# Rounding activations through an int32 buffer in place of adding and subtracting a large constant

## The chip, the cores and the metric

One Trainium2 chip, all 8 of its cores. Each core runs the same program on its own batch element (one sequence of 4096 positions with 1024 channels) and the cores exchange nothing. The metric is the device time of the slowest core, in microseconds (us).

## What is computed

Two layers, each with an attention part and a feed-forward part, all pre-normalized with a residual. The change touches only the last part, a feed-forward part with ternary weights whose input is quantized per position to 8 bits:

```python
act_scale = 127.0 / jnp.maximum(jnp.max(jnp.abs(x), axis=-1, keepdims=True), 1e-05)
x_dq = jnp.clip(jnp.round(x * act_scale), -128.0, 127.0) / act_scale
return jnp.einsum('bsi,oi->bso', x_dq, w) + bias
...
x = x + _L0_attn_ref(_layernorm(x, axis=-1), ...)
x = x + _L0_ffn_ref(_layernorm(x, axis=-1), ...)
x = x + _L1_attn_ref(_layernorm(x, axis=-1), ...)
x = x + _L1_ffn_ref(_layernorm(x, axis=-1), L1_ffn_packed_weight, L1_ffn_weight_scale, L1_ffn_bias)
```

## The kernel before

One launch runs four phases one behind the other, with a barrier on all engines between them (`Plan.barrier`): phase 1 the first attention, phase 2 the first feed-forward part, phase 3 the banded attention, phase 4 the quantized feed-forward part (`emit_p4`). Activations pass between phases through DRAM tensors (SCR in the profile), laid out channels by positions.

There is no scheduler. Every operation is appended to the list of its engine in the order in which the Python code calls for it (`Plan.emit`, L47 to L68), and each engine works its list off in that order. VectorE (DVE in the profile), ScalarE (ACT) and GpSimd each have one semaphore that every instruction of the engine raises, and `emit` adds to each instruction a wait for the value that its own engine reached just before it. So on VectorE every instruction waits for the end of the one ahead of it, besides the waits that its call names.

Phase 4 first unpacks the ternary weights into `wt`. Then it goes over 8 tiles `tc` of 512 positions. The tile stands in `x3col` as 8 blocks of 128 channels by 512 positions, one of two buffers, loaded by a DMA from the SP queue and stored at the end by a DMA from the GpSimd queue. For each tile:

- `emit_stats` and `emit_apply` do the layer norm: casts and squares, sums on TensorE with a column of ones, Ln and Exp for the root on ScalarE, then 16 passes on VectorE (L122) that write `xn3`.
- 32 transposes on TensorE (L86) into two alternating PSUM banks `Tf`, each emptied by a copy on VectorE (L127), bring positions onto the partitions: `xtm` holds four quarters `ti` of 128 positions by 1024 channels.
- The quantization of each quarter, all on VectorE but for two steps. `vmax` (L133) finds the largest absolute value of each position (`mcol`), two small passes (L105) bound it and divide it by 127 (`invcol`), ScalarE forms 1/invcol as Exp(-Ln(invcol)) (`ascol`, L96), and three passes over 128x1024 f32 values (L108, called at L1008 to L1011) quantize in place. Adding MAGIC = 12582912.0 (1.5 x 2^23) in f32 leaves no bits below one, so adding it and subtracting it again rounds to a whole number:

```python
p.ts(tmi, tmi, ascol[:], MAGIC, ALU.mult, ALU.add,
     waits=[(sc, as_sc)], inc=ve)
p.ts(tmi, tmi, MAGIC, -128.0, ALU.subtract, ALU.max, inc=ve)
p.ts(tmi, tmi, 127.0, invcol[:], ALU.min, ALU.mult, inc=ve)
```

- 32 transposes back, again through the two banks `Tf`. The transposes of a quarter wait for its last pass (`qdone[ti]`). The copies that empty the banks (L127, into `qfm`, bf16) stand on VectorE behind all four quarters, since the loops are written one behind the other.
- The projection: 8 output blocks of 8 matmuls each (L76), which wait for the last copy into `qfm` (`q_ready`), with the scale and residual on VectorE (L116) and the bias on ScalarE (L96).

A line number in the profile is that of the helper that issues the operation: `ts` with two operations is L108, with one L105; `vcopy` is L127, `vmax` L133. The profile writes `p_xtm` for the buffer `p4_xtm`, and so on.

Of the kernel before, what the change touches and what calls it, by code (L numbers as in the profile page):

```python
# [8 lines left out]
I32 = mybir.dt.int32  # L9
AF = mybir.ActivationFunctionType  # L10
ALU = mybir.AluOpType
# [6 lines left out]
MAGIC = 12582912.0  # L18
# [155 lines left out]
class Builder:  # L174
# [722 lines left out]
    def emit_p4(self):  # L897
        nc, p, d = self.nc, self.plan, self.d
        gd, sc, ve, pe = self.gd, self.sc, self.ve, self.pe
# [4 lines left out]
        sb = lambda name, shape, dt: es4.enter_context(nc.sbuf_tensor(name, shape, dt))  # L904
# [12 lines left out]
        for ot in range(NDC):  # L917
# [8 lines left out]
            for j in range(4):  # L926
# [3 lines left out]
                else:  # L930
                    p.ts(ei[:], buf[:], 2 * j, None, ALU.logical_shift_right,
                         inc=ve)
# [18 lines left out]
        xtm = sb("p4_xtm", [128, T], F32)  # L951
        qfm = sb("p4_qfm", [128, T], BF16)
        xb16 = [sb(f"p4_xb16{i}", [128, 512], BF16) for i in range(2)]
        sqb16 = [sb(f"p4_sqb16{i}", [128, 512], BF16) for i in range(2)]
        mcol = sb("p4_mcol", [128, 1], F32)
        mcol2 = sb("p4_mcol2", [128, 1], F32)
        ascol = sb("p4_ascol", [128, 1], F32)
        invcol = sb("p4_invcol", [128, 1], F32)
# [13 lines left out]
        for tc in range(8):  # L972
            x3col = x3col2[tc % 2]
            lds = [self.lxA, self.lxB][tc % 2]
            w = [store_done[tc - 2]] if tc - 2 in store_done else []
            if tc == 0:
                w += [(ve, wt_ready), (pe, wt_pe)]
            p.dma("sync", x3col.ap().rearrange("p (c j) -> p c j", c=NDC),
                  src_r[:, :, tc * 512:(tc + 1) * 512], waits=w, inc=lds)
            nld = lds.n  # L980
            bc = self.emit_stats(
                lambda i, b=x3col: b[:, i * 512:(i + 1) * 512], 512, NDC,
                ab, bb, [(lds, nld)],
                war_bank=[(ve, apply_done)], cast_bufs=(xb16, sqb16))
            apply_done = self.emit_apply(
                lambda dc, b=x3col: b[:, dc * 512:(dc + 1) * 512],
                lambda dc: xn3[:, dc * 512:(dc + 1) * 512],
                512, NDC, ab, bb, bc)
            for ti in range(4):
                for dc in range(NDC):  # L990
                    p.trans(Tf[dc % 2],
                            xn3[:, dc * 512 + ti * 128: dc * 512 + (ti + 1) * 128],
                            self.ident_f32[:],
                            waits=[(ve, apply_done), (ve, tf_war[dc % 2])], inc=pe)
                    p.vcopy(xtm[:, ti * 1024 + dc * 128: ti * 1024 + (dc + 1) * 128],
                            Tf[dc % 2], waits=[(pe, pe.n)], inc=ve)
                    tf_war[dc % 2] = ve.n
            qdone = {}
            for ti in range(4):
                tmi = xtm[:, ti * 1024:(ti + 1) * 1024]  # L1000
                p.vmax(mcol[:], tmi, True, inc=ve)
                p.ts(mcol[:], mcol[:], 1e-5, None, ALU.max, inc=ve)
                p.ts(invcol[:], mcol[:], 1.0 / 127.0, None, ALU.mult, inc=ve)
                inv_ve = ve.n
                p.act(mcol2[:], invcol[:], AF.Ln, waits=[(ve, inv_ve)], inc=sc)
                p.act(ascol[:], mcol2[:], AF.Exp, scale=-1.0, inc=sc)
                as_sc = sc.n
                p.ts(tmi, tmi, ascol[:], MAGIC, ALU.mult, ALU.add,  # L1008
                     waits=[(sc, as_sc)], inc=ve)
                p.ts(tmi, tmi, MAGIC, -128.0, ALU.subtract, ALU.max, inc=ve)  # L1010
                p.ts(tmi, tmi, 127.0, invcol[:], ALU.min, ALU.mult, inc=ve)  # L1011
                qdone[ti] = ve.n
            for ti in range(4):
                for dc in range(NDC):
                    p.trans(Tf[dc % 2],
                            xtm[:, ti * 1024 + dc * 128: ti * 1024 + (dc + 1) * 128],
                            self.ident_f32[:],
                            waits=[(ve, qdone[ti]), (ve, tf_war[dc % 2])], inc=pe)
                    p.vcopy(qfm[:, dc * 512 + ti * 128: dc * 512 + (ti + 1) * 128],
                            Tf[dc % 2], waits=[(pe, pe.n)], inc=ve)  # L1020
                    tf_war[dc % 2] = ve.n
            q_ready = ve.n
            for ot in range(NDC):
                ybk = yb[ot % 2]
                pot = ot - 2 if ot >= 2 else (6 + ot if tc > 0 else None)
                war = [(sc, epi_done[pot])] if pot in epi_done else []
                if ot == 0 and tc == 0:
                    war.append((ve, self.p6_setup_war))
                for ic in range(NDC):
                    p.mm(ybk, wt[:, ic * D + ot * 128: ic * D + (ot + 1) * 128],  # L1030
                         qfm[:, ic * 512:(ic + 1) * 512], ic == 0, ic == NDC - 1,
                         waits=[(ve, q_ready), (ve, wt_ready)] +
                         (war if ic == 0 else []),
                         inc=pe if ic == NDC - 1 else None)
                y_done = pe.n
                tm = self.sq[ot % 2][:, 0:512]
                wts = [(pe, y_done)] + war
                p.stt(tm, ybk, self.ws_col[:], x3col[:, ot * 512:(ot + 1) * 512],
                      ALU.mult, ALU.add, waits=wts, inc=ve)
                p.act(x3col[:, ot * 512:(ot + 1) * 512], tm, AF.Identity,  # L1040
                      bias=self.bias1_sb[:, ot:ot + 1], waits=[(ve, ve.n)], inc=sc)
                epi_done[ot] = sc.n
            self.sq_ve_war = ve.n
            self.sq_war = 0
            last_sc = sc.n
            gds = [gd, self.gdB][tc % 2]
            p.dma("gpsimd", dst_w[:, :, tc * 512:(tc + 1) * 512],
                  x3col.ap().rearrange("p (c j) -> p c j", c=NDC),
                  waits=[(sc, last_sc)], inc=gds)
            store_done[tc] = (gds, gds.n)  # L1050
# [75 lines left out]
```

How the kernel before makes its waits and increments, by code:

```python
            def section(e, _ops=ops):  # L161
                for fn, wl, inc, by in _ops:
                    for s, v in wl:
                        e.wait_ge(s.h, v)
                    if fn is None:
                        continue
                    ins = fn(e)
                    if inc is not None:
                        ins.then_inc(inc.h, by)
```

## Time and profile before

| what | us |
|---|---|
| median of the timed runs (two: 6372.62 and 6379.12) | 6375.87 |
| the profiled execution, its own time | 6415.04 |
| span of the slowest core of that execution (core 6), first to last instruction | 6413.5 |
| spans of the other cores | 6363.4 to 6398.5 |
| phase 4 from its first tile on, within that span | 5590 to 6413.5 |

The profile is one execution on the slowest core. Busy time of an engine counts its instructions; TensorE (PE) is the matmul engine, PEld its weight loads. The granted clock of TensorE is given as a share of 2.4 GHz. An idle time is put down to what ended last before the engine went on ("<-").

### The profile page before, as it was taken

How to read it: one execution, taken by the hardware profiler on the slowest of the kernel's cores; microseconds unless marked ns; L12 is line 12 of the kernel's file. 1: busy time of each engine (PE TensorE's matmuls, PEld its weight loads, DVE VectorE, ACT ScalarE, POOL GpSimd, SP SyncE). 2: the span in 40 equal slices, each digit the busy share in tenths (PEclk: the TensorE clock that was granted, in tenths of full speed). 3: DMA queues.
4: the chain of work that ended last, by engine and by line, in shares of the span. 5: the costliest groups of instructions: out<-in, count | busy, mean ns of one | idle time of the engine just before them, and what ended most of it. 6: DMA issues, size and time to landing. Idle time of an engine off the chain costs nothing.

```text
span 6413.5 us, 50375 instructions; the slowest of 8 cores (6363.4 to 6413.5 us)
## 1 busy us (share of the span) xinstructions
PE 3798.6 (59%) x14770; PEld 1409.0 (22%) x14770; DVE 2041.3 (32%) x4506; ACT 1743.1 (27%) x1790; POOL 54.9 (1%) x94
## 2 busy tenths in 40 slices
PE   3375665755757631888888886555555455255545
PEld 0011111211111110333333332222222222022212
DVE  5513222132231211122222211233334433455555
ACT  2174554734646441111111110111111111001111
POOL 0000000000000000000000000000000000000000
PEclk6576666656656565999998988667766666556556
DMA  2100000000000034100011112000000000101010
GB/s 79 40 1 27 27 0 27 1 27 27 1 27 27 0 116 149 40 27 27 33 34 40 40 40 97 32 27 27 27 27 27 27 14 11 36 27 53 27 53 27
DMA packets 73466, 222.43 MB, mean 35 GB/s; under 512 B 5618, under 2 KB 6642, under 8 KB 70130
## 3 DMA queue, kind: packets, MB, share of 16 engines
q1 hardware_dynamic: 58482, 152.09, 7.3%
q0 software_dynamic: 14720, 67.11, 2.7%
q8 instruction: 129, 2.11, 0.1%
q14 instruction: 135, 1.11, 0.1%
HBM read 152.08 MB, written 67.11 MB: 34 GB/s over the span
## 4 chain that ended last, share of the span: by engine, by line
PE 48%; DVE 25%; ACT 11%; issue 9%; DMA 5%; DVEq 2%; ACTq 0%; SPq 0%; POOL 0%; POOLq 0%
PE pW L76 31%; PE p L76 10%; ACT p_ate L96 5%; ACT p_ato L96 5%; DVE sqb L122 4%; PE pW L86 4%; DVE p_xn L122 3%; PE p L86 2%; DVEq L164 2%; DMA p_x1col<-SCR 1%; DVE p_ate L122 1%; DVE p_ato L122 1%; DVE p_osb L127 1%; DVE p_vc L127 1%; DVE p_vtmp L105 1%
## 5 line engine op out<-in xcount | busy, mean ns | idle before, releaser
L76 PE MATMUL pW<-p_xn,p_kc 64*128 64x512 bf16 x2304 | 705.5, 508 | 281.0 <-ACT p_ate L96 138.1
L96 ACT ACTIVATE p_ate<-pW 128x1536 bf16<-128x1536 f32 (+2 forms) x408 | 560.9, 1375 | 855.7 <-PE pW L76 837.5
L96 ACT ACTIVATE p_ato<-pW 128x1536 bf16<-128x1536 f32 (+2 forms) x408 | 560.9, 1375 | 41.6 <-PE pW L76 7.5
L76 PE MATMUL p<-p_ate,p_vc 128*64 128x512 bf16 x1152 | 478.0, 548 | 135.4 <-DVE p_ato L122 135.1
L79 PE MATMUL p<-p_ato,p_vc 128*64 128x512 bf16 x1152 | 483.9, 547 | 10.9 <-ACT p_ato L96 10.5
L76 PE MATMUL pW<-p_xn,p_wg 128*128 128x512 bf16 x1536 | 384.4, 396 | 103.5 <-DVE p_xn L122 103.5
L122 DVE TENSOR_TENSOR p_x1c<-p_xc,p 64x512 f32<-64x512 f32 x128 | 87.7, 686 | 1074.7 <-PE p L79 1066.0
L76 PE MATMUL pW<-p_xn,p_wq 128*128 128x512 bf16 x1536 | 366.4, 406 | 103.4 <-DVE p_xn L122 103.4
L76 PE MATMUL p<-p_h,p_wd 128*128 128x512 bf16 x1536 | 348.6, 384 | 69.3 <-DVE p_xres L122 61.2
L76 PE MATMUL pW<-p_xn,p_wu 128*128 128x512 bf16 x1536 | 375.0, 388 | 0.0
L76 PEld LDWEIGHTS pW<-p_xn,p_kc 64*128 64x128 bf16 x2304 | 161.5, 106 | 802.8 <-issue 767.5
L86 PE MATMUL pW<-ident_f,p_vtmp 128*128 128x128 f32 x256 | 114.4, 447 | 374.5 <-DVE p_vtmp L105 374.5
L122 DVE TENSOR_TENSOR p_h<-p_h,pW 128x512 bf16<-128x512 bf16 x192 | 132.1, 688 | 573.3 <-PE pW L76 532.2
L96 ACT ACTIVATE p_h<-pW 128x512 bf16<-128x512 f32 x192 | 114.6, 597 | 535.7 <-PE pW L76 535.6
L127 DVE CAST p_vtm<-p 128x128 bf16<-128x128 f32 x256 | 74.6, 291 | 567.6 <-PE p L86 567.6
L76 PEld LDWEIGHTS pW<-p_xn,p_wq 128*128 128x128 bf16 x1536 | 157.5, 103 | 321.0 <-issue 197.2
L76 PEld LDWEIGHTS p<-p_ate,p_vc 128*64 128x64 bf16 x1152 | 126.7, 138 | 458.4 <-issue 446.4
L76 PEld LDWEIGHTS pW<-p_xn,p_wg 128*128 128x128 bf16 x1536 | 154.3, 101 | 309.5 <-issue 157.9
L86 PE MATMUL pW<-ident_f,p_xtm 128*128 128x128 f32 x256 | 107.5, 446 | 190.9 <-DVE p_qfm L127 142.4
L76 PEld LDWEIGHTS p<-p_h,p_wd 128*128 128x128 bf16 x1536 | 147.2, 98 | 270.7 <-issue 120.1
L86 PE MATMUL p<-ident_f,p_v 128*128 128x128 f32 x256 | 109.2, 427 | 161.6 <-DVE p_vtm L127 153.7
L76 PE MATMUL pW<-p_x1col,ones_col 128*1 128x512 f32 x128 | 68.9, 621 | 228.1 <-DMA p_x1col<-SCR 228.1
(121 smaller groups left out, 3983.5 us busy)
## 6 DMA issues: line engine op xcount, KB each, us to landing
p_xcol<-XIN SPq DMA_DIRECT2D x8, 2048.0 KB, 11.4
p_xc<-XIN SPq DMA_DIRECT2D x8, 2048.0 KB, 11.0
SCR<-p_x1c POOLq DMA_DIRECT2D x8, 2048.0 KB, 12.8
p_x1col<-SCR SPq DMA_DIRECT2D x8, 2048.0 KB, 10.9
p_xres<-SCR SPq DMA_DIRECT2D x64, 256.0 KB, 2.8
SCR<-p_xres POOLq DMA_DIRECT2D x64, 256.0 KB, 2.5
p_x2col<-SCR SPq DMA_DIRECT2D x8, 2048.0 KB, 9.0
SCR<-p_x2col POOLq DMA_DIRECT2D x8, 2048.0 KB, 7.6
```

The source lines that it names most:

```text
L76: fn = lambda e, o=out, l=lhsT, r=rhs, s1=start, s2=stop: e.matmul(o, l, r, start=s1, stop=s2)
L79: fn = lambda e, o=out, l=lhsT, r=rhs, s1=start, s2=stop, t=tp: e.matmul(o, l, r, start=s1, stop=s2, tile_position=t)
L86: lambda e, o=out, i=in_, d=ident: e.transpose(o, i, d), waits, inc)
L96: lambda e, o=out, i=in_, f=func, k=kw: e.activation(out=o, in_=i, func=f, **k), waits, inc)
L105: fn = lambda e, o=out, i=in0, a=s1, p0=op0: e.tensor_scalar(out=o, in0=i, scalar1=a, scalar2=None, op0=p0)
L122: lambda e, o=out, a=in0, b=in1, p=op: e.tensor_tensor(out=o, in0=a, in1=b, op=p), waits, inc)
L127: "vector", lambda e, o=out, i=in_: e.tensor_copy(out=o, in_=i),
L164: e.wait_ge(s.h, v)
```

## The change

The rounding no longer comes from MAGIC. The first pass only multiplies by `ascol`; a copy casts the result to int32 into a new buffer `qint` (one buffer for all quarters, 4 KB on each partition), where the conversion rounds; a copy casts it back to f32 into `xtm`; the clip to -128 and 127 becomes a pass with two constants; the last pass only multiplies by `invcol`. So five passes over 128x1024 values stand where three stood, in all 32 quarters.

```diff
@@ -951,6 +951,7 @@
         xtm = sb("p4_xtm", [128, T], F32)
         qfm = sb("p4_qfm", [128, T], BF16)
         xb16 = [sb(f"p4_xb16{i}", [128, 512], BF16) for i in range(2)]
+        qint = sb("p4_qint", [128, 1024], I32)
         sqb16 = [sb(f"p4_sqb16{i}", [128, 512], BF16) for i in range(2)]
         mcol = sb("p4_mcol", [128, 1], F32)
         mcol2 = sb("p4_mcol2", [128, 1], F32)
@@ -1005,10 +1006,12 @@
                 p.act(mcol2[:], invcol[:], AF.Ln, waits=[(ve, inv_ve)], inc=sc)
                 p.act(ascol[:], mcol2[:], AF.Exp, scale=-1.0, inc=sc)
                 as_sc = sc.n
-                p.ts(tmi, tmi, ascol[:], MAGIC, ALU.mult, ALU.add,
+                p.ts(tmi, tmi, ascol[:], None, ALU.mult,
                      waits=[(sc, as_sc)], inc=ve)
-                p.ts(tmi, tmi, MAGIC, -128.0, ALU.subtract, ALU.max, inc=ve)
-                p.ts(tmi, tmi, 127.0, invcol[:], ALU.min, ALU.mult, inc=ve)
+                p.vcopy(qint[:], tmi, inc=ve)
+                p.vcopy(tmi, qint[:], inc=ve)
+                p.ts(tmi, tmi, -128.0, 127.0, ALU.max, ALU.min, inc=ve)
+                p.ts(tmi, tmi, invcol[:], None, ALU.mult, inc=ve)
                 qdone[ti] = ve.n
```

The lists of TensorE, ScalarE, GpSimd and the SP queue keep their rows. VectorE's list changes in two kinds of place. The first is one quarter and the start of the next (here in the first quarters of a tile); `sc` is ScalarE's semaphore and `ve` VectorE's own. Before:

```order
L105 TENSOR_SCALAR p_invcol<-p_mcol 128x1 [waits ve]
L108 TENSOR_SCALAR p_xtm<-p_xtm,p_ascol 128x1024 [waits sc,ve]
L108 TENSOR_SCALAR p_xtm<-p_xtm 128x1024 [waits ve]
L108 TENSOR_SCALAR p_xtm<-p_xtm,p_invcol 128x1024 [waits ve]
L133 TENSOR_REDUCE p_mcol<-p_xtm 128x1 [waits ve]
```

After:

```order
L105 TENSOR_SCALAR p_invcol<-p_mcol 128x1 [waits ve]
L105 TENSOR_SCALAR p_xtm<-p_xtm,p_ascol 128x1024 [waits sc,ve]
L127 CAST p_qint<-p_xtm 128x1024 [waits ve]
L127 CAST p_xtm<-p_qint 128x1024 [waits ve]
L108 TENSOR_SCALAR p_xtm<-p_xtm 128x1024 [waits ve]
L105 TENSOR_SCALAR p_xtm<-p_xtm,p_invcol 128x1024 [waits ve]
L133 TENSOR_REDUCE p_mcol<-p_xtm 128x1 [waits ve]
```

The two casts stand between the pass that waits for ScalarE and the clip, and the next quarter's reduce comes behind them. The second place is the end of the fourth quarter, where the copies into `qfm` follow, on which TensorE waits. Before:

```order
L108 TENSOR_SCALAR p_xtm<-p_xtm,p_ascol 128x1024 [waits sc,ve]
L108 TENSOR_SCALAR p_xtm<-p_xtm 128x1024 [waits ve]
L108 TENSOR_SCALAR p_xtm<-p_xtm,p_invcol 128x1024 [waits ve]
L127 CAST p_qfm<-pW 128x128 [waits pe,ve] x32
L116 SCALAR_TENSOR_TENSOR sqb<-p,ws_col,p_x3col 128x512 [waits pe,ve]
```

After:

```order
L105 TENSOR_SCALAR p_xtm<-p_xtm,p_ascol 128x1024 [waits sc,ve]
L127 CAST p_qint<-p_xtm 128x1024 [waits ve]
L127 CAST p_xtm<-p_qint 128x1024 [waits ve]
L108 TENSOR_SCALAR p_xtm<-p_xtm 128x1024 [waits ve]
L105 TENSOR_SCALAR p_xtm<-p_xtm,p_invcol 128x1024 [waits ve]
L127 CAST p_qfm<-pW 128x128 [waits pe,ve] x32
L116 SCALAR_TENSOR_TENSOR sqb<-p,ws_col,p_x3col 128x512 [waits pe,ve]
```

Eight casts stand ahead of the copies in each tile, two for each quarter.

## Rows read from the trace of the kernel before

**Rows 1.** The page of the profile: its busy us (share of the span) and instructions of each engine
```profile
PE 3798.6 (59%) x14770; PEld 1409.0 (22%) x14770; DVE 2041.3 (32%) x4506; ACT 1743.1 (27%) x1790; POOL 54.9 (1%) x94
```

**Rows 2.** Busy time by stretch: first and last tile of phase 4 (eight tiles)
```profile
core 6: us, PE busy (x) PEld busy (x) DVE busy (x) ACT busy (x) POOL busy (x), PEclk, DMA share, GB/s
5590.00:5692.00 102.00, 52.54 (x149) 20.00 (x147) 56.90 (x126) 13.55 (x26) 0.89 (x1) 0.62 0.04 14
...
6306.50:6413.50 107.00, 49.41 (x137) 19.55 (x136) 54.16 (x119) 9.56 (x20) 0.89 (x1) 0.59 0.07 28
```

**Rows 3.** The same view: stages of the first tile of phase 4
```profile
5612.50:5629.90 17.40, 13.27 (x32) 5.75 (x32) 9.32 (x32) 0.00 (x0) 0.00 (x0) 0.50 0.00 0
5629.90:5650.50 20.60, 0.66 (x2) 0.29 (x2) 14.90 (x24) 1.62 (x8) 0.00 (x0) 0.50 0.00 0
5650.50:5667.20 16.70, 12.67 (x30) 5.47 (x30) 9.33 (x32) 0.00 (x0) 0.00 (x0) 0.50 0.00 1
```

**Rows 4.** Timeline: start us, duration us, engine, operation [idle before <-releaser]; one tile's quantization
```profile
5629.90 1.22 DVE L133 TENSOR_REDUCE p_mcol<-p_xtm 128x1 f32<-128x1024 f32 x1
...
5632.46 0.75 DVE L108 TENSOR_SCALAR p_xtm<-p_xtm,p_ascol 128x1024 f32<-128x1024 f32 x1 [0.82 <-ACT p_ascol L96]
5633.32 0.69 DVE L108 TENSOR_SCALAR p_xtm<-p_xtm 128x1024 f32<-128x1024 f32 x1
5634.12 0.75 DVE L108 TENSOR_SCALAR p_xtm<-p_xtm,p_invcol 128x1024 f32<-128x1024 f32 x1
5634.97 1.22 DVE L133 TENSOR_REDUCE p_mcol<-p_xtm 128x1 f32<-128x1024 f32 x1
...
5635.02 0.66 PE L86 MATMUL pW<-ident_f,p_xtm 128*128 128x128 f32 x2 [5.69 <-DVE p_xtm L108]
...
5650.55 0.68 DVE L127 CAST p_qfm<-pW 128x128 bf16<-128x128 f32 x2
...
5650.99 0.84 PE L86 MATMUL pW<-ident_f,p_xtm 128*128 128x128 f32 x2 [15.31 <-DVE p_qfm L127]
```

**Rows 5.** Chain of waits within 5629.9 to 5651 us, shares by line
```profile
by line: DVE p_xtm L108 42.4%; DVE p_mcol L133 23.4%; issue 14.7%; ACT p_ascol L96 4.0%; ACT p_mcol L96 4.0%; DVE p_mcol L105 3.1%; DVE p_invcol L105 3.1%; DVEq L164 2.8%; PE pW L86 2.2%; DVE p_qfm L127 1.4%; ACTq L164 1.0%
```

**Rows 6.** VectorE's groups by line and shape: count | busy us, mean ns | idle before
```profile
L105 DVE TENSOR_SCALAR p_vtmp<-p_xn,sgv 128x128 f32<-128x128 bf16 x256 | 73.2, 286 | 28.2 <-DVE p_vc L127 0.8 <-DVE p_kc L105 0.5
L105 DVE TENSOR_SCALAR p_kc<-p_xn,sgq 128x128 bf16<-128x128 bf16 x256 | 65.1, 254 | 28.2 <-DVE p_kc L105 0.9
...
L133 DVE TENSOR_REDUCE p_mcol<-p_xtm 128x1 f32<-128x1024 f32 x32 | 39.0, 1220 | 3.3
...
L127 DVE CAST p_xb<-p_x3col 128x512 bf16<-128x512 f32 x64 | 27.3, 427 | 36.7 <-PE pW L76 25.5 <-DMA p_x3col<-SCR 9.3
...
L108 DVE TENSOR_SCALAR p_xtm<-p_xtm,p_ascol 128x1024 f32<-128x1024 f32 x32 | 24.1, 753 | 26.6 <-ACT p_ascol L96 26.6
...
L108 DVE TENSOR_SCALAR p_xtm<-p_xtm 128x1024 f32<-128x1024 f32 x32 | 22.2, 694 | 3.8 <-DVE p_xtm L108 0.5
...
L127 DVE CAST p_wq<-p_wl 128x3072 bf16<-128x3072 f32 x8 | 14.1, 1760 | 31.5 <-DMA p_wl<-wqkv 31.5
...
L127 DVE CAST p_ef<-p_ei 128x256 f32<-128x256 int32 x32 | 9.4, 293 | 3.3
...
L105 DVE TENSOR_SCALAR p_wg<-p_wl 128x1536 bf16<-128x1536 int32 x8 | 7.7, 960 | 56.5 <-DMA p_wl<-w0g 56.5
```

**Rows 7.** Who waited for whom in phase 4: us in total, times, longest us
```profile
DVE p_xtm L108 <- ACT p_ascol L96: 26.6, 32, 1.2
```

**Rows 8.** TensorE's timeline, projection of the first tile
```profile
5667.29 3.55 PE L76 MATMUL p<-p_qfm,p_wt 128*128 128x512 bf16 x8 [0.61 <-DVE p_qfm L127]
...
5682.67 1.89 PE L76 MATMUL pW<-p_qfm,p_wt 128*128 128x512 bf16 x8 [0.19 <-ACT p_x3col L96]
```

**Rows 9.** TensorE by stretch: busy (x), granted clock, DMA share, GB/s
```profile
5667.30:5670.80 3.50, 3.50 (x9) 0.52 0.00 0
5672.80:5674.60 1.80, 1.80 (x8) 1.00 0.02 5
```

## The prediction

> **What bounds the kernel now.** Only the last phase is touched, so I asked first whether that phase has any slack. The page shows no engine full over the span of 6413.5 us: TensorE 59%, VectorE (DVE) 32% [rows 1]. Such averages do not price an edit, so I read the two stretches that hold the first and the last of the phase's eight tiles, about 102 us each; in each VectorE is busy 54 to 57 us and TensorE 49 to 53 us, with DMA at 4 to 7% [rows 2]. Neither is full, so they must be taking turns. The table by stage of the first tile shows this: from 5612.5 the transposes in, from 5629.9 to 5650.5 the quantization with VectorE busy 14.90 of 20.6 us and TensorE 0.66, then the transposes out, then the projection [rows 3].
>
> The question is then what ends the quantization stage. The timeline of its first quarter reads as a string of single instructions on VectorE: the reduce (1.22 us), two one-column steps, a hop to ScalarE for Ln and Exp (VectorE idle 0.82 us), and three passes over 128x1024 values, starting at 5632.46, 5633.32 and 5634.12; the next reduce starts at 5634.97 [rows 4]. Each instruction starts about 0.11 us after the one before it ended (5632.46 + 0.75 = 5633.21, next start 5633.32). TensorE does two transposes as soon as the first quarter is ready and then waits 15.31 us, because both of its transpose banks are full and the copy that empties them stands on VectorE behind the other three quarters [rows 4]. The chain of waits in that stretch is this same string: 42.4% lies in the three passes, 23.4% in the reduce, and TensorE has 2.2% [rows 5]. The stage has no slack: what is added to VectorE there is added to the end.
>
> **What the change removes and adds.** Per quarter of a tile it replaces three passes by five. In order: a multiply by the column ascol, a cast f32 to int32, a cast int32 to f32, a max/min with constants, a multiply by the column invcol. Three of the five have rows.
>
> The first and the last pass, with a column operand, took 753 ns each (the row of the first stands for both), the one with constants only 694 ns [rows 6]. What decides is the column operand, not the number of arithmetic steps: the one-step pass vtmp on 128 columns with one column operand takes 286 ns, that is 59 ns over the line of the passes without one (below: 694 - 896 x 0.521 = 227 ns at 128 columns), and 753 - 694 is 59 ns too, with two steps [rows 6]. So dropping the MAGIC step from the first pass and the min from the last saves nothing: they stay at 753 ns, and the middle pass stays at 694 ns.
>
> The two casts are new. Casts from f32 to bf16 took 427 ns at 512 columns and 1760 ns at 3072: (1760 - 427) / 2560 = 0.521 ns a column, and 427 + 512 x 0.521 = 694 ns at 1024, the same as the f32 pass with constants; so converting costs nothing by itself [rows 6]. Passes that read int32 lie on that line too: int32 to f32 at 256 columns 293 ns (the line gives 294), int32 to bf16 at 1536 columns 960 ns (the line gives 960) [rows 6]. For f32 to int32 no row exists. I take 694 ns for both.
>
> One added pass is 0.694 us and a gap of about 0.107 us; the middle pass's own start-to-start step says the same, 5634.12 - 5633.32 = 0.80 us [rows 4]. Two passes make 1.60 us for a quarter; four quarters by eight tiles make 32 quarters: +51.2 us, call it **+52 us** with a rare longer pause between two passes.
>
> What could hide it? VectorE's idle 0.82 us for ScalarE, 26.6 us in all over 32 quarters [rows 7], lies before the first pass, which needs ascol, and the casts come after it; they cannot slide into it. TensorE's waits on the copies only grow: its 15.31 us become about 20.1 (three more quarters at 1.60), its 5.69 us become 7.3. Behind the added passes on VectorE stand the next quarter's reduce and, behind the fourth, the 32 copies to qfm, on which all transposes and then all projection matmuls wait. Load and store of a tile are far off: the DMA engines are busy 4 to 7% of a tile's 102 us [rows 2]. The new buffer qint is one buffer reused by each quarter, but writer and reader are both VectorE in order, so it costs no wait beyond the one that each pass already has. The quick waits on VectorE's own semaphore are in the 0.107 us.
>
> Bounds of the unknown casts. Above: both run at the pace of the reduce, the slowest row of this width, 1220 ns [rows 6]: 64 x (1.22 + 0.107) = +85 us; only one of them: 32 x (0.80 + 1.327) = +68 us. Below: kc (bf16 to bf16) takes 254 ns where vtmp (bf16 to f32) takes 286 at 128 columns, 0.25 ns a column less [rows 6]; at 1024 columns that would be some 438 ns, and +35 us for two. Less than nothing is excluded, as nothing is removed whose price could fall. The value I take sits on the row of the same width in bytes, so nearer the lower end.
>
> A rule to weigh: the Trainium skill, page "VectorE: DVE Perf Modes", section "The TRN2 errata", prices an SBUF to SBUF pass at 58 + FD/Accel cycles of 0.96 GHz, an estimate of 594 ns for 1024 f32 values at two a cycle; the sum by it would be 64 x (0.594 + 0.107) = 45 us. The same section says that this formula comes out too low, and the trace sides with that remark: the pass measured 694 ns.
>
> **The sum.** The profiled execution took 6415.04 us (span 6413.5); with +52 it would take 6467. It lies 39 us (0.6%) above the median of the two timed runs, 6375.87. The sum is made of VectorE steps of constant length, so I add it to the median: 6375.87 + 52 = 6428 us, +0.8%. About 2% (127.5 us) is what a measurement of this kernel can tell from no change, so the forecast is: slower, but within 2%.
>
> **Rivals.**
> First, the casts go one value a cycle. For it: no pass in the trace turns f32 into int32, and the reduce shows what such a pace costs. Against it: every pass with an int32 input lies on the fast line [rows 6]. Its time is 6376 + 68 to 85, that is 6444 to 6461 us. The Trainium skill's page "Vector Engine (DVE) Microarchitecture Reference", section 5.1 on performance modes, asks of this fast mode only that both sides are in SBUF with a suitable outer size and says nothing of the type; the rows with int32 inputs agree, an int32 output is in none.
>
> Second, the casts are hidden, and the time stays at 6376 us: the stage would have to be paced by TensorE or ScalarE. Against it: TensorE is busy 0.66 of 20.6 us there and ScalarE 1.62 [rows 3]. The same result would come if the copies behind the stage had slack to give back, but they go pair by pair with TensorE, from whenever they start: the transposes that had waited 15.31 us start 0.44 us after VectorE's first copy does [rows 4].
>
> Third, slower by over 2%, by TensorE's clock. In the first tile its granted clock is 0.50 (1.2 GHz) in all stages up to the projection, 0.52 during the first eight projection matmuls (3.55 us), and 1.00 (2.4 GHz) soon after (1.89 us for eight) [rows 3, 8, 9]. If the longer idle kept the clock at its lower level for the whole projection, the seven later groups, now some 1.97 us apart ((5682.67 - 5667.29 - 3.55) / 6, seven groups of 8 matmuls after the first), would take 3.55 each: 7 x 1.58 x 8 tiles = 88 us more, with the casts 140 us: 6516 us, +2.2%. It decides once the low level holds for six of these seven: beside 52 us from the casts, 127.5 needs 75.5 us more, or 48 of the 56 later groups. Against it: before the rise stand 16.7 us of transposes, which the change leaves alone, and the clock is at 0.50 throughout them and before them already [rows 3]; the idle that grows lies ahead of these.
>
> **How the numbers follow.** Forecast (+35 to +60 us) 0.81; casts at one value a cycle, one or both, 0.11; hidden 0.02; clock or anything else beyond 2%, 0.03; disturbance of the comparison or a small effect outside phase 4, 0.03. The range starts at the lower bound of the casts, 6376 + 35 = 6411, less 5 for the spread of the two runs (6372.62 to 6379.12), so 6406; it ends at both casts slow, 6461, and 4 for that spread, 6465. Faster by over 2%: 0.01, as nothing is taken away. Within 2%: the first three cases and most of the last, 0.96. Slower by over 2%: 0.03.
>
> **What would show each step.** In the profile after: 32 casts to qint and 32 from it, of 694 ns (1.2 us for the first rival); the multiply passes still at 753 and the max/min at 694 ns; 1.60 us more between one reduce and the next, so a tile of about 108.8 us; TensorE's waits near 20.1 and 7.3 us; the same first-group and later-group times in the projection; phases 1 to 3 unchanged. I am wrong if the multiply passes drop to 694 ns or below with one step less, if a cast is off the line, or if the tile grows by much more or less than 6.4 us with the passes as forecast.

## The result and the profile after

Over all comparable runs the changed kernel takes 1.0097 times the time of the kernel before (95% interval 1.0073 to 1.0122), that is 62 us more, between 47 and 78. Three of its twelve recorded runs, and three of the ten before, were over 100 us longer at a lower granted clock and are left out of the ratio. The medians of the rest are 6378 us before and 6429 us after, 51 us apart. The forecast was +52 us and 6428 us; why the ratio says some 10 us more than the medians is taken up in the section on why the prediction was right.

The page of the profile after, slowest core, head and busy times. It answers to [rows 1]:

```profile
span 6424.9 us, 50503 instructions; the slowest of 8 cores (6397.7 to 6424.9 us)
...
PE 3762.5 (59%) x14770; PEld 1406.5 (22%) x14770; DVE 2085.5 (32%) x4570; ACT 1744.0 (27%) x1790; POOL 54.9 (1%) x94
```

VectorE has 64 instructions more (4570 for 4506) and is busy 44.2 us longer (2085.5 for 2041.3), which is 64 x 0.694 = 44.4. The span itself is only 11 us longer than that of the profile before. That comparison misleads: phases 1 to 3 differ between single executions and cores by more than that. The start of the first reduce of phase 4 lies between 5581 and 5630 us on the eight cores before and between 5566 and 5592 us after. So what the change does has to be read inside phase 4.

VectorE's groups by line and shape (count | busy us, mean ns | idle before), answering to [rows 6]:

```profile
L105 DVE TENSOR_SCALAR p_xtm<-p_xtm,p_ascol 128x1024 f32<-128x1024 f32 x32 | 24.1, 753 | 26.6 <-ACT p_ascol L96 26.6
L105 DVE TENSOR_SCALAR p_xtm<-p_xtm,p_invcol 128x1024 f32<-128x1024 f32 x32 | 24.1, 753 | 3.4
...
L108 DVE TENSOR_SCALAR p_xtm<-p_xtm 128x1024 f32<-128x1024 f32 x32 | 22.2, 694 | 3.4
L127 DVE CAST p_xtm<-p_qint 128x1024 f32<-128x1024 int32 x32 | 22.2, 694 | 3.3
L127 DVE CAST p_qint<-p_xtm 128x1024 int32<-128x1024 f32 x32 | 22.2, 694 | 3.7 <-DVE p_xtm L105 0.5
```

All five passes have the forecast length: 753 ns with a column operand although each lost one of its two steps, 694 ns with constants, and 694 ns for both casts, also for the one that writes int32, of which the trace before had no row.

The timeline of the first tile on core 3, answering to [rows 4]:

```profile
5592.24 1.22 DVE L133 TENSOR_REDUCE p_mcol<-p_xtm 128x1 f32<-128x1024 f32 x1
...
5594.80 0.75 DVE L105 TENSOR_SCALAR p_xtm<-p_xtm,p_ascol 128x1024 f32<-128x1024 f32 x1 [0.82 <-ACT p_ascol L96]
5595.65 0.69 DVE L127 CAST p_qint<-p_xtm 128x1024 int32<-128x1024 f32 x1
5596.45 0.69 DVE L127 CAST p_xtm<-p_qint 128x1024 f32<-128x1024 int32 x1
5597.25 0.69 DVE L108 TENSOR_SCALAR p_xtm<-p_xtm 128x1024 f32<-128x1024 f32 x1
5598.05 0.75 DVE L105 TENSOR_SCALAR p_xtm<-p_xtm,p_invcol 128x1024 f32<-128x1024 f32 x1
5598.91 1.22 DVE L133 TENSOR_REDUCE p_mcol<-p_xtm 128x1 f32<-128x1024 f32 x1
...
5598.95 0.66 PE L86 MATMUL pW<-ident_f,p_xtm 128*128 128x128 f32 x2 [7.28 <-DVE p_xtm L105]
...
5619.27 0.69 DVE L127 CAST p_qfm<-pW 128x128 bf16<-128x128 f32 x2
...
5619.71 0.84 PE L86 MATMUL pW<-ident_f,p_xtm 128*128 128x128 f32 x2 [20.10 <-DVE p_qfm L127]
```

From one reduce to the next it is now 6.67 us (5598.91 - 5592.24) where it was 5.07 (5634.97 - 5629.90 in [rows 4]): 1.60 us, as forecast. TensorE's two waits are 7.28 and 20.10 us, forecast 7.3 and 20.1. Nothing came into the wait for ScalarE, still 0.82 us.

The stretch of the quantization in the table by stretch, answering to the second row of [rows 3]:

```profile
core 3: us, PE busy (x) PEld busy (x) DVE busy (x) ACT busy (x) POOL busy (x), PEclk, DMA share, GB/s
...
5592.20:5619.20 27.00, 0.66 (x2) 0.29 (x2) 20.46 (x32) 1.62 (x8) 0.00 (x0) 0.50 0.00 0
```

It takes 27.0 us for 20.6. TensorE is still busy 0.66 us in it, ScalarE 1.62. The projection behind it in TensorE's timeline, answering to [rows 8]:

```profile
5636.36 3.52 PE L76 MATMUL p<-p_qfm,p_wt 128*128 128x512 bf16 x8 [0.61 <-DVE p_qfm L127]
5639.71 1.89 PE L76 MATMUL pW<-p_qfm,p_wt 128*128 128x512 bf16 x8
5641.83 1.89 PE L76 MATMUL p<-p_qfm,p_wt 128*128 128x512 bf16 x8 [0.23 <-ACT p_x3col L96]
```

The first eight matmuls take 3.52 us at a granted clock of 0.50 and the following eights 1.89 us, as in the first tile before (3.55, 1.91 and 1.89 us); from 5641.83 the clock is 1.00. Other tiles differ, before and after: over all 64 tiles of the eight cores the second group takes 1.89 to 2.51 us before (median 2.34) and 1.89 to 3.07 after (median 2.55). From first to last matmul the projection takes 17.36 us before and 17.35 after, on average, for all that TensorE idled 4.8 us longer.

For the sum I use one measure for every kernel, the **tile step**: the time from the start of the first tile's first reduce to that of the eighth tile's, divided by 7, median of the eight cores, times read in the chain of waits. It leaves phases 1 to 3 out. One row of the view by tile gives the start of the first and of the last of all 32 reduces, so seven tiles and three quarters of an eighth; here before on core 6 and after on core 3 (columns: min/median/max ns, first and last start):

```profile
L133 DVE TENSOR_REDUCE p_mcol<-p_xtm x32: 1219/1220/1220, 5629.9 to 6362.1; 128x1 f32<-128x1024 f32 x32
```

```profile
L133 DVE TENSOR_REDUCE p_mcol<-p_xtm x32: 1219/1219/1221, 5592.2 to 6372.2; 128x1 f32<-128x1024 f32 x32
```

732.2 us and 780.0 us, 47.8 more (seven tiles at 6.19 and three quarters at 1.60 make 48). The tile step was 102.40 us (102.18 to 102.60 over the cores) and is 108.59 us (108.50 to 108.69): 6.19 us a tile, 49.5 us for eight tiles. Forecast were 6.4 a tile and 51.2 us. From the first reduce to the end of the execution the median core takes 782.7 us before and 832.2 after, the same 49.5.

### The profile page after: what moved, and what is told of

Same layout as the page of the kernel before. It is cut to its first block, busy times and chain, and to the rows that moved or that the text cites. A ratio compares the mean times of both kernels' runs of the same rounds, so it can differ in the third digit from the quotient of the medians.

```text
span 6424.9 us, 50503 instructions; the slowest of 8 cores (6397.7 to 6424.9 us)
## 1 busy us (share of the span) xinstructions
PE 3762.5 (59%) x14770; PEld 1406.5 (22%) x14770; DVE 2085.5 (32%) x4570; ACT 1744.0 (27%) x1790; POOL 54.9 (1%) x94
## 4 chain that ended last, share of the span: by engine, by line
PE 47%; DVE 25%; ACT 11%; issue 9%; DMA 5%; DVEq 2%; ACTq 0%; SPq 0%; POOL 0%; POOLq 0%
PE pW L76 31%; PE p L76 10%; ACT p_ate L96 5%; ACT p_ato L96 5%; DVE sqb L122 4%; PE pW L86 4%; DVE p_xn L122 3%; PE p L86 2%; DVEq L164 2%; DMA p_x1col<-SCR 1%; DVE p_ato L122 1%; DVE p_ate L122 1%; DVE p_vc L127 1%; DVE p_osb L127 1%; DVE p_vtmp L105 1%
## 5 line engine op out<-in xcount | busy, mean ns | idle before, releaser
L76 PE MATMUL pW<-p_xn,p_wq 128*128 128x512 bf16 x1536 | 348.9, 392 | 103.4 <-DVE p_xn L122 103.4
## 6 DMA issues: line engine op xcount, KB each, us to landing
p_xcol<-XIN SPq DMA_DIRECT2D x8, 2048.0 KB, 10.4
```

The source lines that it names most:

```text
L76: fn = lambda e, o=out, l=lhsT, r=rhs, s1=start, s2=stop: e.matmul(o, l, r, start=s1, stop=s2)
```

## The experiments

The theory to test: VectorE's string of instructions bounds the quantization, a pass costs 160 ns, 0.521 ns a column (59 ns more with a column operand) and 0.107 us of gap, whatever it converts, and every part of that which falls in no wait is added to the end. The rivals: conversion has a price of its own; TensorE's clock pays for longer idling; VectorE work costs its length wherever it stands.

**Copies in place of casts.**

```diff
-        qint = sb("p4_qint", [128, 1024], I32)
+        qint = sb("p4_qint", [128, 1024], F32)
```

> The changed kernel with qint as f32 instead of int32, so both new passes are plain f32 copies (the rounding is left out). Theory (a pass costs its length plus the gap, whatever it converts): the copies take 694 ns like the casts did, the quarter step is the same 6.67 us, and the time is +52 us on the kernel before, ratio 1.008. Rival (converting has a price of its own): the copies are shorter than 694 ns and the time lies below +52, by 32 us if a copy took 0.2 us instead.

Measured: ratio 1.0063 (1.0042 to 1.0083), tile step 108.61 us (after: 108.59). VectorE's groups of this kernel:

```profile
L127 DVE COPY p_qint<-p_xtm 128x1024 f32<-128x1024 f32 x32 | 22.2, 694 | 3.6 <-DVE p_xtm L105 0.5
L127 DVE COPY p_xtm<-p_qint 128x1024 f32<-128x1024 f32 x32 | 22.2, 694 | 3.3
```

Plain copies take what the casts took. The conversion costs nothing; what the change pays for are two more passes. The interval and that of the changed kernel, 1.0073 to 1.0122, hardly overlap although the work on VectorE is equal to the nanosecond; ratios of these runs are good to perhaps 0.3%, and the tile step is the sharper measure. It has a scatter of its own: the part of a tile outside the quantization, which the edits leave alone, averages 81.92 us before and 81.5 to 82.0 in the other runs, so the tile step is good to some 0.3 us, 3 us for eight tiles.

**The casts twice.**

```diff
                 p.vcopy(qint[:], tmi, inc=ve)
                 p.vcopy(tmi, qint[:], inc=ve)
+                p.vcopy(qint[:], tmi, inc=ve)
+                p.vcopy(tmi, qint[:], inc=ve)
```

> The changed kernel with the pair of casts done twice, four casts in each quarter, same values. Theory (VectorE's string bounds the stage, each pass fully exposed): +1.60 us a quarter more than the changed kernel, so +103 us on the kernel before, ratio 1.016; TensorE's long wait grows from 20.1 to 24.9 us and the projection's groups stay at 3.55 and 1.9 us. Rival (TensorE's clock follows the idle time): later projection groups near 3.55 us and more than +125 us. Rival (partly hidden by something): clearly less than +90 us.

Measured: ratio 1.0152 (1.0132 to 1.0171), +97 us; tile step 114.86 us, that is 12.46 above before and 6.27 above after. Who waited for whom, and TensorE's timeline at the first projection:

```profile
PE pW L86 <- DVE p_qfm L127: 221.8, 119, 24.9
```

```profile
5649.30 3.19 PE L76 MATMUL p<-p_qfm,p_wt 128*128 128x512 bf16 x7 [0.99 <-DVE p_qfm L127]
5652.29 2.71 PE L76 MATMUL pW<-p_qfm,p_wt 128*128 128x512 bf16 x8
5654.84 1.89 PE L76 MATMUL p<-p_qfm,p_wt 128*128 128x512 bf16 x8
```

The cost is linear, 6.2 us for each pair of casts in a tile's four quarters. TensorE's longest wait is 24.9 us, and still only the first group and a part of the second (2.71 us, at a granted clock of 0.67) are slow; from the third on it is 1.89. A slow part of the second group is nothing new: over all tiles and cores that group has a median of 2.34 us before and 2.46 here, the third takes 1.89 to 1.93 us in both, and the whole projection 17.36 and 17.31 us on average. So up to 25 us of idle time cost no projection time that could be seen, and the clock rival is out in this range.

**Rounding in the output of a pass.** No casts of their own; multiply writes int32, the clip reads it.

```diff
-                p.ts(tmi, tmi, ascol[:], None, ALU.mult,
+                p.ts(qint[:], tmi, ascol[:], None, ALU.mult,
                      waits=[(sc, as_sc)], inc=ve)
-                p.vcopy(qint[:], tmi, inc=ve)
-                p.vcopy(tmi, qint[:], inc=ve)
-                p.ts(tmi, tmi, -128.0, 127.0, ALU.max, ALU.min, inc=ve)
+                p.ts(tmi, qint[:], -128.0, 127.0, ALU.max, ALU.min, inc=ve)
```

> Rounding by int32, but without casts of their own: the multiply by ascol writes int32 into qint, and the clip reads int32 and writes f32; three passes as in the kernel before. Theory (types are free, passes cost): the passes take 753, 694 and 753 ns and the time is that of the kernel before, ratio 1.000 (+-0.003). Rival (int32 output has a price in a pass that also computes): the first pass is longer than 753 ns, up to 1279 ns (one value a cycle: 1220 + 59) and +17 us.

Measured: ratio 0.9985 (0.9969 to 1.0001), tile step 102.38 us (before: 102.40).

```profile
L105 DVE TENSOR_SCALAR p_qint<-p_xtm,p_ascol 128x1024 int32<-128x1024 f32 x32 | 24.1, 753 | 26.6 <-ACT p_ascol L96 26.6
...
L108 DVE TENSOR_SCALAR p_xtm<-p_qint 128x1024 f32<-128x1024 int32 x32 | 22.2, 694 | 3.8 <-DVE p_qint L105 0.5
```

The same int32 rounding as in the changed kernel costs nothing when it rides on passes that are there anyway. So the price of the change is the two passes, not the way of rounding.

**A cast in the wait for ScalarE.** The kernel before, with an unused cast ahead of the pass that waits.

```diff
+                p.vcopy(qint[:], tmi, inc=ve)
                 p.ts(tmi, tmi, ascol[:], MAGIC, ALU.mult, ALU.add,
                      waits=[(sc, as_sc)], inc=ve)
```

> The kernel before, with one extra cast to int32 for each quarter, put just before the first pass, where VectorE waits for ScalarE; its result is not used. Theory (a pass costs only what does not fit into a wait): the wait of 0.82 us shrinks by 0.80, 0 to 3 us in all, ratio 1.000. Rival (a VectorE pass costs its length anywhere, for instance because the hop starts later or the pass delays ScalarE): +26 us, ratio 1.004.

Measured: ratio 1.0038 (1.0008 to 1.0067), which speaks for the rival; but the tile step is 102.51 us, 0.11 above before, which speaks for the theory. The timeline of one quarter:

```profile
5702.37 1.22 DVE L133 TENSOR_REDUCE p_mcol<-p_xtm 128x1 f32<-128x1024 f32 x1
...
5703.96 0.15 DVE L105 TENSOR_SCALAR p_invcol<-p_mcol 128x1 f32<-128x1 f32 x1
5704.22 0.69 DVE L127 CAST p_qint<-p_xtm 128x1024 int32<-128x1024 f32 x1
5705.02 0.75 DVE L108 TENSOR_SCALAR p_xtm<-p_xtm,p_ascol 128x1024 f32<-128x1024 f32 x1
```

Reduce to first pass is 2.65 us (5705.02 - 5702.37) where before it was 2.56 (5632.46 - 5629.90): 0.09 us for a pass that is 0.69 us long. That is 0.36 us a tile; the quantization did grow by 0.38 us a tile, averaged over all tiles and cores, and the rest of the tile happened to be 0.2 us shorter. Of the seven times behind the ratio four lie at 6373 to 6395 us and three at 6421 to 6437. As ratio and trace disagreed, the same kernel ran again.

> The kernel before with one unused cast to int32 in each quarter's wait for ScalarE, once more, since its ratio (1.0038, interval 1.0008 to 1.0067) and its trace (phase 4 longer by about 1 us) disagreed. Theory (hidden in the wait): phase 4 again within 3 us of before on every core and the ratio's interval holds 1.000. Rival (the cast costs its length): ratio 1.004 again, and then the cost must stand somewhere in the trace.

Measured: ratio 0.9996 (0.9973 to 1.0018), tile step 102.45 us. Two tile steps and the second ratio agree: the cast is hidden but for 0.09 us a quarter, and the first ratio was scatter.

**Two casts in that wait.**

```diff
+                p.vcopy(qint[:], tmi, inc=ve)
+                p.vcopy(qint[:], tmi, inc=ve)
                 p.ts(tmi, tmi, ascol[:], MAGIC, ALU.mult, ALU.add,
                      waits=[(sc, as_sc)], inc=ve)
```

> The kernel before with two unused casts in each quarter's wait for ScalarE. Theory: the wait of 0.82 us holds only the first; the second is exposed with 0.694 + 0.107 us, so phase 4 grows by 32 x (0.09 + 0.80) = 28 us, ratio 1.0045; VectorE no longer waits for ScalarE at all. Rival (each costs its length): +51 us, ratio 1.008.

Measured: ratio 1.0034 (1.0003 to 1.0066), tile step 105.73 us, 3.33 above before, 26.6 us for eight tiles.

```profile
5601.74 0.15 DVE L105 TENSOR_SCALAR p_invcol<-p_mcol 128x1 f32<-128x1 f32 x1
5602.00 1.49 DVE L127 CAST p_qint<-p_xtm 128x1024 int32<-128x1024 f32 x2
5603.60 0.75 DVE L108 TENSOR_SCALAR p_xtm<-p_xtm,p_ascol 128x1024 f32<-128x1024 f32 x1
```

No idle time is left before the first pass, and the second cast is paid in full. Together with the run before, this shows the rule at work at both ends: a pass is free up to the wait that it falls in, and beyond it costs its whole length.

**One pair of casts for the whole tile.** `qint` is four times as wide, and `inv4` keeps the `invcol` of each quarter in a column of its own.

```diff
...
-                p.vcopy(qint[:], tmi, inc=ve)
-                p.vcopy(tmi, qint[:], inc=ve)
+            p.vcopy(qint[:], xtm[:], inc=ve)
+            p.vcopy(xtm[:], qint[:], inc=ve)
+            for ti in range(4):
+                tmi = xtm[:, ti * 1024:(ti + 1) * 1024]
                 p.ts(tmi, tmi, -128.0, 127.0, ALU.max, ALU.min, inc=ve)
-                p.ts(tmi, tmi, invcol[:], None, ALU.mult, inc=ve)
+                p.ts(tmi, tmi, inv4[:, ti:ti + 1], None, ALU.mult, inc=ve)
```

> The changed kernel with one pair of casts per tile, 128x4096 wide, between the multiplies of all four quarters and their clips (qint four times as large). Same values converted, 6 passes fewer per tile. Theory (a pass is 160 ns fixed, 0.521 ns a column, and a gap of 0.107 us): a wide cast takes 160 + 2133 = 2293 ns; 6 x 0.267 = 1.6 us less per tile, 12.8 us less than the changed kernel, so +39 us on the kernel before, ratio 1.006. TensorE's first two transposes start later but nothing follows from it. Rival (late readiness of the first quarter matters, since TensorE had two transposes done early): up to 1.1 us a tile given back, +48 us.

Measured: ratio 1.0052 (1.0025 to 1.0079), tile step 106.78 us, 1.81 below the changed kernel's, 14.5 us for eight tiles (expected 12.8).

```profile
L127 DVE CAST p_qint<-p_xtm 128x4096 int32<-128x4096 f32 x8 | 18.3, 2293 | 0.8
L127 DVE CAST p_xtm<-p_qint 128x4096 f32<-128x4096 int32 x8 | 18.3, 2293 | 0.8
```

and who waited for whom:

```profile
PE pW L86 <- DVE p_xtm L105: 166.7, 8, 21.1
```

2293 ns for 4096 columns is what 160 + 4096 x 0.5208 gives: the length is a fixed part and a slope. TensorE's first transposes wait 21.1 us here instead of 7.3, and nothing follows from it.

**The casts on ScalarE, beside the chain.** The kernel before, with two further casts of each quarter into buffers that nothing reads.

```diff
-                            Tf[dc % 2], waits=[(pe, pe.n)], inc=ve)
+                            Tf[dc % 2], waits=[(pe, pe.n), (sc, side_sc)], inc=ve)
...
                 qdone[ti] = ve.n
+                p.scopy(side[:], tmi, waits=[(ve, ve.n)], inc=sc)
+                p.scopy(side2[:], side[:], inc=sc)
+                side_sc = sc.n
```

> The kernel before (rounding with MAGIC), with two casts of each quarter on ScalarE, to int32 and back, into buffers that nothing reads. Theory (only VectorE's string counts, ScalarE has room): two copies of about 1.1 us run beside the next quarter's reduce and passes; but the next quarter's Ln waits behind them: they start when the last pass ends, the next Ln comes 1.9 us later, so about 0.3 us of each of the first three quarters is delayed, 0 to 10 us in all, ratio 1.000 to 1.002. Rival (work beside VectorE costs as much, through shared memory access or waits): +30 us or more.

Measured: ratio 0.9984 (0.9937 to 1.0032), too wide to tell 8 us; tile step 103.34 us, 0.94 above before, 7.5 us for eight tiles.

```profile
5603.94 1.04 ACT L101 CAST p_side<-p_xtm 128x1024 int32<-128x1024 f32 x1 [2.73 <-DVE p_xtm L108]
5605.07 1.04 ACT L101 CAST p_side<-p_side 128x1024 f32<-128x1024 int32 x1
5606.21 0.20 ACT L96 ACTIVATE p_mcol<-p_invcol 128x1 f32<-128x1 f32 x1
```

```profile
DVE p_xtm L108 <- ACT p_ascol L96: 37.0, 32, 1.6
```

Two such conversions, 1.04 us each here, cost 7.5 us instead of 49.5 when they stand beside VectorE's string. The VectorE passes beside them keep their length (753, 694, 753 and 1220 ns). What they cost is the next quarter's Ln, which stands behind them on ScalarE: the first passes wait 37.0 us in all where they waited 26.6 [rows 7]. That is 10.4 us, and the quantization grew by just that, 1.30 us a tile; the tile step shows 7.5 because the rest of the tile was 0.3 us shorter, within its scatter. Nothing reads the results here. In the changed kernel the clip reads them, so casts moved to ScalarE would stand in the string with their 1.04 us; no run shows what that would cost.

**Two passes instead of three.**

```diff
-                p.ts(tmi, tmi, MAGIC, -128.0, ALU.subtract, ALU.max, inc=ve)
-                p.ts(tmi, tmi, 127.0, invcol[:], ALU.min, ALU.mult, inc=ve)
+                p.ts(tmi, tmi, MAGIC, invcol[:], ALU.subtract, ALU.mult, inc=ve)
```

> The kernel before without the clip (left out: max with -128, min with 127), so that rounding and both multiplies fit in two passes instead of three. Theory: both passes take 753 ns, one pass of 694 + 107 ns is saved per quarter, 32 x 0.80 = 25.6 us less than before, ratio 0.996. Rival (VectorE's string is not what ends the stage): no change.

Measured: ratio 0.9966 (0.9923 to 1.0009), tile step 99.01 us, 3.39 below before, 27.1 us for eight tiles. The two passes took 753 and 752 ns. The same rule holds downwards. By its arithmetic, which no run puts to the test, the clip never acts: ascol is 127 over the position's largest absolute value, so that no product is beyond 127 by more than a rounding error, and it rounds to 127.

**One reduce and one hop for a tile.** The clip is left out as in the run above, and one reduce writes a column of four values, one for each quarter, which the column steps and ScalarE's Ln and Exp then treat at once. The lines below show the reduce and the first pass alone.

```diff
-            for ti in range(4):
-                tmi = xtm[:, ti * 1024:(ti + 1) * 1024]
-                p.vmax(mcol[:], tmi, True, inc=ve)
+            p.vmax(mcol[:], xtm.ap().rearrange("p (q j) -> p q j", q=4),
+                   True, inc=ve)
...
+            for ti in range(4):
+                tmi = xtm[:, ti * 1024:(ti + 1) * 1024]
+                p.ts(tmi, tmi, ascol[:, ti:ti + 1], MAGIC, ALU.mult, ALU.add,
+                     waits=[(sc, as_sc)], inc=ve)
```

> As the run without the clip, and the four quarters share one reduce, one pair of column steps and one hop to ScalarE per tile (columns of four values). Theory: besides 25.6 us for the third pass, three hops per tile go (5632.46 - 5629.90 - 1.33 = 1.23 us each) and three times the reduce's fixed part of about 0.26 us with its gap, 3 x 1.49 x 8 = 36 us; in all 61 us less than before, 6315 us, ratio 0.990. Rival (VectorE then waits for TensorE or the projection instead): less than 30 us gained.

Measured: ratio 0.9903 (0.9860 to 0.9945), 62 us less than before; tile step 94.51 us, 7.89 below before, 63 us for eight tiles.

```profile
L133 DVE TENSOR_REDUCE p_mcol<-p_xtm 128x4 f32<-128x4096 f32 x8 | 35.4, 4419 | 0.8
```

**Rounding in the output, and the last multiply on ScalarE.** As the run above, also without the clip; `qint` holds all four quarters. The edit is shown against the run above.

```diff
-                p.ts(tmi, tmi, ascol[:, ti:ti + 1], MAGIC, ALU.mult, ALU.add,
-                     waits=[(sc, as_sc)], inc=ve)
-                p.ts(tmi, tmi, MAGIC, invcol[:, ti:ti + 1],
-                     ALU.subtract, ALU.mult, inc=ve)
-                qdone[ti] = ve.n
+                qi = qint[:, ti * 1024:(ti + 1) * 1024]
+                p.ts(qi, tmi, ascol[:, ti:ti + 1], None, ALU.mult,
+                     waits=[(sc, as_sc)], inc=ve)
+                p.act(tmi, qi, AF.Copy, scale=invcol[:, ti:ti + 1],
+                      waits=[(ve, ve.n)], inc=sc)
+                qdone[ti] = sc.n
...
-                            waits=[(ve, qdone[ti]), (ve, tf_war[dc % 2])], inc=pe)
+                            waits=[(sc, qdone[ti]), (ve, tf_war[dc % 2])], inc=pe)
```

> As the batched run, but rounding by a multiply that writes int32 on VectorE (one pass a quarter, 753 ns), and the multiply by invcol, read from int32, on ScalarE (no clip). Theory: four VectorE passes go (4 x 0.86 = 3.4 us a tile), and the first copies into qfm can follow 3.4 us after the first pass, since ScalarE has quarter one ready about 2 us after it started and needs about 1.1 to 1.3 us for each further quarter, less than the 4.2 us of a quarter's transposes: 27 us less than the batched run, about 6290 us, ratio 0.986. Rival (ScalarE's passes are slower than VectorE's eight transposes and copies of a quarter, or delay them): no gain on the batched run.

Measured: ratio 0.9847 (0.9816 to 0.9879), median 6287 us, 1.5% below the kernel before; tile step 91.18 us, 11.22 below before and 3.33 below the run above, 26.6 us for eight tiles. Its timeline in the first tile:

```profile
5588.10 4.42 DVE L133 TENSOR_REDUCE p_mcol<-p_xtm 128x4 f32<-128x4096 f32 x1
...
5593.90 3.33 DVE L105 TENSOR_SCALAR p_qint<-p_xtm,p_ascol 128x1024 int32<-128x1024 f32 x4 [0.83 <-ACT p_ascol L96]
5594.80 4.88 ACT L96 ACTIVATE p_xtm<-p_qint,p_invcol 128x1024 f32<-128x1024 int32 x4 [1.08 <-DVE p_qint L105]
...
5596.20 0.66 PE L86 MATMUL pW<-ident_f,p_xtm 128*128 128x128 f32 x2 [8.67 <-ACT p_xtm L96]
5597.33 0.69 DVE L127 CAST p_qfm<-pW 128x128 bf16<-128x128 f32 x2
...
5597.77 0.84 PE L86 MATMUL pW<-ident_f,p_xtm 128*128 128x128 f32 x2 [0.91 <-DVE p_qfm L127]
```

The copies into qfm start 3.43 us after the first pass (5597.33 - 5593.90) and run while ScalarE is still at the later quarters. So the change's own idea, rounding by int32, can stand in a faster kernel: no pass is spent on the conversion, and VectorE has one pass a quarter left besides its share of the reduce. What the int32 output and what the move to ScalarE are worth singly, no run separates; the int32 output by itself, in three passes, had gained nothing.

The tile steps together, and their differences times eight:

| kernel | tile step us | against before, 8 tiles | expected | ratio (interval) |
|---|---|---|---|---|
| before | 102.40 | | | |
| the change | 108.59 | +49.5 | +52 | 1.0097 (1.0073 to 1.0122) |
| f32 copies | 108.61 | +49.7 | +52 | 1.0063 (1.0042 to 1.0083) |
| casts twice | 114.86 | +99.7 | +103 | 1.0152 (1.0132 to 1.0171) |
| rounding in the output | 102.38 | -0.2 | 0 | 0.9985 (0.9969 to 1.0001) |
| one cast in the wait, run twice | 102.51, 102.45 | +0.9, +0.4 | 0 to 3 | 1.0038 (1.0008 to 1.0067), 0.9996 (0.9973 to 1.0018) |
| two casts in the wait | 105.73 | +26.6 | +28 | 1.0034 (1.0003 to 1.0066) |
| one wide pair | 106.78 | +35.0 | +39 | 1.0052 (1.0025 to 1.0079) |
| casts on ScalarE | 103.34 | +7.5 | 0 to 10 | 0.9984 (0.9937 to 1.0032) |
| two passes | 99.01 | -27.1 | -26 | 0.9966 (0.9923 to 1.0009) |
| one hop a tile | 94.51 | -63.1 | -61 | 0.9903 (0.9860 to 0.9945) |
| int32 output, ScalarE multiply | 91.18 | -89.8 | -88 | 0.9847 (0.9816 to 0.9879) |

## Why the prediction was right

**The stage has no slack.** Held, and shown from both sides: passes added or taken away on VectorE appear in the tile step at 0.77 to 0.85 us each (after, casts twice, two casts in the wait, two passes), while conversions put into a wait or on another engine, with nothing waiting for their results, nearly vanish.

**Dropping a step saves nothing; the column operand decides.** Held: 753, 694 and 753 ns, with the same steps or fewer.

**Both casts at 694 ns.** Held to the nanosecond. The open one, f32 to int32, is settled by the row of the changed kernel and by the run with f32 copies. The rival of one value a cycle (1220 ns) is out. The rule of the Trainium skill on the fast mode ("Vector Engine (DVE) Microarchitecture Reference", section 5.1), which asks nothing of the type, agrees with these rows.

**0.107 us of gap, 1.60 us a quarter.** Held: 6.67 for 5.07 us from reduce to reduce.

**The sum of 51.2 us.** In the traces 49.5, 1.7 us less, that is 0.2 us a tile. That is half of the 0.42 us by which the cores before differ among themselves (102.18 to 102.60). Averaged over all tiles and cores, the quantization, from the first reduce to the first copy into `qfm`, takes 20.44 us before and 26.76 after, 6.33 more and so within 0.07 of the 6.40; the rest of the tile takes 81.92 and 81.82. Of the 0.07 us, 0.04 are VectorE's longer pauses, for which the forecast had rounded up to 52: they came about half as often after. The 0.1 us in the rest of the tile I leave open.

**Hidden casts.** The rival fell, as did the thought that the wait for ScalarE could take them: it can only take what stands before the first pass. The one-cast run shows that the wait itself would have had the room.

**TensorE's clock.** The rival fell for 20 us of idle time and, with the casts twice, for 25 us: the projection takes 17.36, 17.35 and 17.31 us before, after and with the casts twice. The prediction had read one tile, in which the second group ran at 1.91 us; in the median tile it was still partly slow, 2.34 us, before the change.

**The whole.** Forecast 6428 us and +0.8%; the measured ratio gives +62 us with 47 to 78 as its interval, which holds the +49.5 us of phase 4 only at its lower end. The rest, some 12 us, has no counterpart in the traces, where phases 1 to 3 are if anything shorter after; the f32 copies, equal on VectorE, came out at +40 us (27 to 53). The single times show where it comes from. The ratio follows the means, and three of the nine times after (6453, 6458 and 6465 us) stand apart from the other six (6421 to 6432). The mean of those six is 51 us above the mean before, 6375.6 us; with the three it is 61. Why those three came out 27 to 39 us above the mean of the six is not shown, but the medians, 51 us apart, and the traces agree on about 50 us. How many such times fell into the comparison is luck, and so is how near the ratio came to the forecast; the 51 us of the medians is not.

## What to carry to other kernels

Price an added pass by three numbers from the trace (fixed part, slope, gap) and then ask only one more thing: in whose wait does it fall. If in none, it is paid in full, and how cheap it looks beside the engine's busy share (32% here) means nothing. A type conversion is best written as the output or input type of a pass that is there anyway; as a pass of its own it costs a pass. And where runs scatter by more than the effect, measure the step of the loop that was touched, on all cores.

## What the runs showed of the hardware

- Writing int32 from f32 costs VectorE nothing extra, alone (694 ns for 128x1024) or in a multiply by a column (753 ns), and reading it costs nothing (694 ns for the cast back and for the clip that reads int32).
- ScalarE takes longer for the same: 1.04 us for a copy with conversion of 128x1024, in either direction, and 1150 ns for a multiply by a column from int32 to f32. Where it stood beside VectorE's string that mattered little. How much of it is the conversion, no run shows.
- A column operand costs a VectorE pass over 128x1024 59 ns (753 against 694 ns), a second arithmetic step nothing.
- TensorE's granted clock, at 0.50 through the quantization and the transposes, was back at 1.00 by the third group of the projection in every tile after and with the casts twice, with idle waits of up to 20.1 and 24.9 us ahead of it.
- One reduce over 128x4096 into four columns takes 4419 ns against 4 x 1220, a slope of (4419 - 1220) / 3072 = 1.041 ns a column. The Trainium skill, "Vector Engine (DVE) Microarchitecture Reference", section 5.2, gives 1.0417 ns for one value a cycle; the rows agree.
